# A quantised feed-forward phase with its transposes moved from TensorE to DMA and its output product run two tiles late

## What was changed

The last phase is called with crossbar=True, so that its branches "skew" run: hidden and input tiles are transposed by DMA (only tiles 0 and 1 of the input and the last tile of the hidden values stay on TensorE), ScalarE normalises the input and rounds half of h, and the output product of tile n - 2 runs in tile n. In it, y is evicted between the first gate and the first up eviction, the input step has two buffers, and the scale pair of the next tile comes behind the chain of h. The phase b_ changes too: its second input tile is transposed by TensorE, GpSimd rounds both halves of h, and the moments of the next input, the rows sent on to phase c_ and an eviction come later in the tile. Smaller parts: a barrier of all engines after phase a_ goes, the identity has its own semaphore and an earlier load there, the first ctx_lo goes from GpSimd to VectorE, and loads of phase c_ are issued at other tiles of b_.

The diff, cut to its core:

```diff
@@ -93,7 +93,6 @@
     nc.clear_and_free_semaphores(t.semaphores)
-    nc.all_engine_barrier()
...
@@ -253,9 +252,10 @@
                 sp.dma_start(ctx_raw[:, :, :], d["ctxT"][0]).then_inc(loaded["ctx"], 16)
+                sp.dma_start(ident[:, :], d["ident"]).then_inc(loaded["ident"], 16)
                 for c in range(NCH):
                     if c == 2:
-                        for dst, src in ((ident[:, :], d["ident"]), (bqk[:, 0, :], d["bq"]), (bqk[:, 1, :], d["bk"]),
+                        for dst, src in ((bqk[:, 0, :], d["bq"]), (bqk[:, 1, :], d["bk"]),
                                          (bv[:, :], row_bcast(d["bv"], D)), (bo[:, :], row_bcast(d["bo"], D))):
...
@@ -428,7 +428,7 @@
                         key_values().then_inc(full["kv"], 1)
-                pe.wait_ge(loaded["const"], 16 * 5)
+                pe.wait_ge(loaded["ident"], 16)
                 pe.wait_ge(init_done, 3)
...
@@ -713,12 +717,12 @@
         HELD.pop("softmax_attention")(t, lambda area, ident, up_free: ffn_program(
-            nc, d, t, width, biased, ternary, src, dst, w_scale, area, ident, up_free))
+            nc, d, t, width, biased, ternary, src, dst, w_scale, area, ident, up_free, crossbar=True))
         return
...
     ffn = ffn_program(nc, d, t, width, biased, ternary, src, dst, w_scale, [area[i] for i in range(4)], crossbar=True)
+    last_rows = t.sem("last_rows")
     store_last = HELD.pop("linear_attention")(ffn)
-    last_rows = t.sem("last_rows")
     HELD["ffn"] = t, ffn, lambda sp: store_last(sp, last_rows), last_rows
...
@@ -791,6 +796,11 @@
     LO = H2 // P
+
+    def x_step_of(n):
+
+        i = n % 2 if skew else 0
+        return x_steps[:, i:i + 1]
...
@@ -856,8 +866,7 @@
             sp.wait_ge(ln["xq"], n + 1)
-            if n > 1:
-                sp.wait_ge(full["up"], 2 * (n - 1))
+            sp.wait_ge(full["up"], 2 * (n - 1))
             sp.dma_start_transpose(xqT_of(n)[:, :, :], xq[:, :]).then_inc(turned["x"], 16)
...
@@ -888,8 +897,6 @@
                 sp.dma_start(out_t[NT - 1], y[:, :]).then_inc(stored, 16)
-            if n == 0:
-                turn_x(1)
             if skew and n + 3 < NT:
...
@@ -961,10 +968,10 @@
             if front:
-                if n > 0:
-                    pe.wait_ge(turned["x"], 16 * n)
+                if n > 1:
+                    pe.wait_ge(turned["x"], 16 * (n - 1))
                 else:
-                    pe.wait_ge(done["xqT"], 1)
+                    pe.wait_ge(done["xqT"], n + 1)
                 for half_no in range(2):
...
@@ -985,13 +992,21 @@
                         last_product(n - 2)
-            if late:
-                pe.wait_ge(lny["yn"], n - 1)
-                if front:
-                    pe.wait_ge(done["gate"], 2 * n + 2)
-                else:
-                    pe.wait_ge(done["ynT"], n - 2)
-                rows_T(n)
+                if n == 0:
+                    pe.wait_ge(done["gate"], 2)
+                    x_T(1)
+            if late and not mid:
+                crossbar_rows(n, front)
+
+        def crossbar_rows(n, front):
+            if n == 2:
+                pe.wait_ge(loaded["const"], 16)
+            pe.wait_ge(lny["yn"], n - 1)
+            if front:
+                pe.wait_ge(done["gate"], 2 * n + 2)
+            else:
+                pe.wait_ge(done["ynT"], n - 2)
+            rows_T(n)
...
@@ -1060,13 +1075,15 @@
         def crossbar_down(n, k):
-            front, mid, _, _, _ = parts(k)
+            front, mid, late, _, _ = parts(k)
             if mid and not skew:
...
                 last_product(n - 1)
+                if late:
+                    crossbar_rows(n, front)
             elif mid and not front:
...
@@ -1122,8 +1138,8 @@
                 act.wait_ge(ln["xq_f"], n + 1)
-                if k > 1 and crossbar:
-                    act.wait_ge(turned["x"], 16 * (n - 1))
+                if n > 2 and crossbar:
+                    act.wait_ge(turned["x"], 16 * (n - 2))
                 elif k > 0:
...
@@ -1161,26 +1177,28 @@
                         quantise_x(n + 1, 2)
+            if n == 0:
+                evict_xT(1)
             if skew and prep:
...
                 normalise_x(n + 2)
+            if front:
+                act.wait_ge(hs["inv"], n + 1)
+                for half_no in range(2):
+                    act.activation(hid(h, half_no), hid(h, half_no), ACT.Identity, bias=magic, scale=h_inv[:, :]).then_inc(hs["hq_f"], 1)
+                if skew and n < NT - 1:
+                    act.wait_ge(hs["hq_f"], 2 * n + 2)
+                    if n > 0:
+                        act.wait_ge(turned["hi"], 16 * n)
+                    act.activation(hid(hq, 1), hid(h, 1), ACT.Identity, bias=minus_magic).then_inc(hs["hq1"], 1)
             if late:
...
                 act.copy(flat(ynT), y_T).then_inc(done["ynT"], 1)
-            if front:
-                act.wait_ge(hs["inv"], n + 1)
-                for half_no in range(2):
-                    act.activation(hid(h, half_no), hid(h, half_no), ACT.Identity, bias=magic, scale=h_inv[:, :]).then_inc(hs["hq_f"], 1)
-                if not (skew and n == NT - 1):
-                    act.wait_ge(hs["hq_f"], 2 * n + 2)
-                    if n > 0:
-                        act.wait_ge(turned["hi"], 16 * n)
-                    act.activation(hid(hq, 1), hid(h, 1), ACT.Identity, bias=minus_magic).then_inc(hs["hq1"], 1)
             if skew and mid and not front:
...
@@ -1256,8 +1274,8 @@
             pool.wait_ge(ln["xq_f"], n + 1)
-            if k > 1 and crossbar:
-                pool.wait_ge(turned["x"], 16 * (n - 1))
+            if n > 2 and crossbar:
+                pool.wait_ge(turned["x"], 16 * (n - 2))
             elif k > 0:
...
@@ -1269,9 +1287,9 @@
             front, mid, _, _, prep = parts(n)
+            if n == 0:
+                rstd_of(ln, moments, var, rstd, 3)
             if skew:
-                if n == 0:
-                    rstd_of(ln, moments, var, rstd, 3)
                 if front:
...
@@ -1284,22 +1302,21 @@
                     pool.tensor_tensor(x_res[:, :], x_res[:, :], down_b[:, :], ALU.add).then_inc(res_ready, 1)
-            else:
-                if 1 <= n < NT - 1:
-                    round_x(n + 1, 2)
+            if front and not (skew and n == NT - 1):
+                for half_no in range(1 if skew else 2):
+                    pool.wait_ge(hs["hq_f"], 2 * n + half_no + 1)
+                    if n > 0:
+                        pool.wait_ge(turned["lo"], 16 * n)
+                        pool.wait_ge(turned["hi"], 16 * n)
+                    pool.tensor_tensor(hid(hq, half_no), hid(h, half_no), magic.unsqueeze(2).broadcast_to([P, 2, Q4]),
+                                       ALU.subtract).then_inc(hs["hq1" if half_no else "hq"], 1)
+            if n + 3 < NT:
+                rstd_of(ln, moments, var, rstd, n + 4)
+            if not skew:
+                if mid:
+                    rstd_of(lny, y_moments, y_var, y_rstd, n)
                 if prep:
-                    rstd_of(ln, moments, var, rstd, n + 3)
-            if front and not (skew and n == NT - 1):
-                pool.wait_ge(hs["hq_f"], 2 * n + 1)
-                if n > 0:
-                    pool.wait_ge(turned["lo"], 16 * n)
-                    pool.wait_ge(turned["hi"], 16 * n)
-                pool.tensor_tensor(hid(hq, 0), hid(h, 0), magic.unsqueeze(2).broadcast_to([P, 2, Q4]),
-                                   ALU.subtract).then_inc(hs["hq"], 1)
-            if skew and n + 3 < NT:
-                rstd_of(ln, moments, var, rstd, n + 4)
-            if not skew and mid:
-                rstd_of(lny, y_moments, y_var, y_rstd, n)
+                    round_x(n + 2, 2)
...
@@ -1364,20 +1381,24 @@
             dve.wait_ge(ln["max"], n + 1)
-            if k > 0:
-                dve.wait_ge(ln["dq"], n)
-            dve.tensor_scalar(x_step[:, :], x_max[:, :], Q_EPS, 1.0 / 127.0, ALU.max, ALU.mult).then_inc(ln["step"], 1)
+            if k > 0 and n > skew:
+                dve.wait_ge(ln["dq"], n - skew)
+            dve.tensor_scalar(x_step_of(n), x_max[:, :], Q_EPS, 1.0 / 127.0, ALU.max, ALU.mult).then_inc(ln["step"], 1)
             dve.wait_ge(ln["step"], n + 1)
-            dve.reciprocal(x_inv[:, :], x_step[:, :]).then_inc(ln["inv"], 1)
+            dve.reciprocal(x_inv[:, :], x_step_of(n)).then_inc(ln["inv"], 1)
         def dequant_x(n):
-            dve.tensor_scalar(x_dq[:, :], w_scale[:, 0:2], x_step[:, :], None, ALU.mult).then_inc(ln["dq"], 1)
+            dve.tensor_scalar(x_dq[:, :], w_scale[:, 0:2], x_step_of(n), None, ALU.mult).then_inc(ln["dq"], 1)
...
         def gate_up_biased(n, half_no, k):
+            gate_biased(n, half_no, k)
+            up_biased(n, half_no)
+
+        def gate_biased(n, half_no, k):
             if half_no == 0:
...
@@ -1471,8 +1493,8 @@
                 h_max_of(n, 0)
-            if prep:
-                x_moments(n + 2)
+            if n == 0:
```

(59 more changed lines are left out.)

## What the kernel has to compute

```python
def bit_linear(x, w, b):
    gamma_x = jnp.clip(jnp.max(jnp.abs(x), axis=-1, keepdims=True), 1e-05, None)
    scale_x = 127.0 / gamma_x
    x_dq = jnp.clip(jnp.round(x * scale_x), -128.0, 127.0) / scale_x
    ...
    gamma_w = jnp.clip(jnp.mean(jnp.abs(w)), 1e-05, None)
    w_dq = jnp.clip(jnp.round(w / gamma_w), -1.0, 1.0) * gamma_w
    ...
    return jnp.einsum('bsd,hd->bsh', x_ste, w_ste) + b
gate = jax.nn.silu(bit_linear(x, gate_w, gate_b))
val = bit_linear(x, val_w, val_b)
return bit_linear(gate * val, out_w, out_b)
...
x = x + _L0_xattn_ref(_layernorm(x, axis=-1), ctx_2048, ctx_2048, mask_BxS2_ff1, ...)
x = x + _L0_ffn_ref(_layernorm(x, axis=-1), L0_ffn_w_gate, L0_ffn_w_up, L0_ffn_w_down)
x = x + _L1_xattn_ref(_layernorm(x, axis=-1), ctx_2048, ...)
x = x + _L1_ffn_ref(_layernorm(x, axis=-1), L1_ffn_gate_w, L1_ffn_gate_b, ...)
```

## Baseline

| | before |
|---|---|
| median of 3 runs | 1745.42 us (1741.47 to 1747.82) |
| profiled execution | 1741.34 us, span 1739.6 us |
| busy: PE, DVE, ACT, POOL | 1650.6, 1262.3, 1048.1, 824.6 us |
| mean granted clock of TensorE | 0.987 |

### Its profile

The page is one execution under the profiler, slowest core; times in us unless marked ns, Lnnn a source line. Parts: engine busy times, 40 slices in busy tenths (PEclk is TensorE's granted clock), DMA queues, the critical chain, the costliest instruction groups (busy, mean ns, idle before and its releaser), DMA issues.

```text
span 1739.6 us, 28740 instructions
## 1 busy us (share of the span) xinstructions
PE 1650.6 (95%) x9720; PEld 1334.1 (77%) x9720; DVE 1262.3 (73%) x2775; ACT 1048.1 (60%) x2093; POOL 824.6 (47%) x886
## 2 busy tenths in 40 slices
PE   7999999689988999999999999999999999889997
PEld 6999989544457988888888888898888988744443
DVE  4333566577766777888778778787887877779996
ACT  4654455267756665666656656566675665556664
POOL 1111111244467364564545635536456364368886
PEclk9999999899999999999999999999999999999999
DMA  8754575657873212114121133221213212232121
GB/s 295 273 238 194 210 278 225 241 136 165 210 184 125 95 50 87 58 53 166 49 86 59 49 116 105 63 84 48 85 61 138 81 49 72 80 133 73 55 74 43
DMA packets 129896, 212.52 MB, mean 122 GB/s; under 512 B 44144, under 2 KB 77936, under 8 KB 125424
## 3 DMA queue, kind: packets, MB, share of 16 engines
q1 hardware_dynamic: 129776, 211.00, 36.4%
HBM read 157.23 MB, written 44.96 MB: 116 GB/s over the span
## 4 chain that ended last, share of the span: by engine, by line
PE 55%; DVE 10%; POOL 6%; issue 5%; ACT 3%; DMA 1%; DVEq 0%; SPq 0%; POOLq 0%; ACTq 0%
PE c_A L65 17%; PE c_D L65 9%; PE c_C L65 5%; PE c_B L65 5%; PE c_B L1817 3%; PE c_C L1817 3%; POOL d_h L1319 2%; PE c_C L1808 2%; PE c_D L1808 2%; PE c_A L1808 2%; PE d_ps L952 2%; PE c_B L1808 2%; DVE b_h L1402 1%; DMA b_hqT<-b_hq 1%; DVE d_up L1391 1%
## 5 line engine op out<-in xcount | busy, mean ns | idle before, releaser
L1984 ACT ACTIVATE c_probs<-c_probs,c_n_bias,c_q_scale 128x384 f32<-128x384 f32 (+1 forms) x256 | 192.5, 753 | 173.2 <-DVE c_n_bias L2252 171.5
L2123 POOL TENSOR_TENSOR c_k_sse<-c_k_ss,c_consts 128x2 f32<-128x2 f32 x64 | 12.6, 197 | 440.0 <-DVE c_k_ss L2207 439.9
L2263 DVE TENSOR_SCALAR c_probs<-c_probs,c_p_inv 128x384 f32<-128x384 f32 (+1 forms) x256 | 104.6, 451 | 4.5
L65 PE MATMUL c_D<-c_wq_hi,c_xnT_hi 128*128 128x512 f32 x256 | 105.7, 413 | 0.0
L65 PE MATMUL c_D<-c_wq_hi,c_xnT_lo 128*128 128x512 f32 x256 | 100.4, 392 | 0.0
L65 PE MATMUL c_D<-c_wq_lo,c_xnT_hi 128*128 128x512 f32 x256 | 99.8, 390 | 0.0
L2203 DVE TENSOR_TENSOR c_oT_lo<-c_A,c_oT_hi 128x512 fp32r<-128x512 f32 x64 | 44.2, 691 | 73.1 <-ACT c_oT_hi L1998 73.0
L65 PE MATMUL c_A<-c_probsT_hi,c_v_hi 128*128 128x512 f32 x224 | 89.0, 397 | 0.3 <-DVE c_probsT_lo L2203 0.3
L65 PE MATMUL c_A<-c_probsT_hi,c_v_lo 128*128 128x512 f32 x224 | 88.6, 395 | 0.0
L65 PE MATMUL c_A<-c_probsT_lo,c_v_hi 128*128 128x512 f32 x224 | 88.5, 395 | 0.0
L2111 POOL TENSOR_TENSOR c_q_rows<-c_q_a,c_q_b 128x512 f32<-128x512 f32 x64 | 83.0, 1297 | 6.9 <-POOL c_q_b L2107 3.8
(11 more groups left out here) (301 smaller groups left out, 5794.2 us busy)
## 6 DMA issues: line engine op xcount, KB each, us to landing
a_ffn_raw<-in_ffn_w SPq DMA_DIRECT2D x8, 3072.0 KB, 17.2
a_ffn_raw<-in_ffn_w SPq DMA_DIRECT2D x8, 2496.0 KB, 10.4
c_raw_xn<-xnT SPq DMA_DIRECT2D x64, 256.0 KB, 3.4
c_raw_ctx<-in_ctxT SPq DMA_DIRECT2D x32, 512.0 KB, 4.9
c_x_res<-xw SPq DMA_DIRECT2D x32, 512.0 KB, 3.7
xw<-c_y SPq DMA_DIRECT2D x32, 512.0 KB, 3.2
ffn_ternary<-a_ffn_out SPq DMA_DIRECT2D x4, 1536.0 KB, 15.2
ffn_ternary<-a_ffn_out SPq DMA_DIRECT2D x4, 1248.0 KB, 8.0
```

What stands on the lines that cost most here:

```text
L65: mm = pe.matmul(out, a, b, start=(k == 0), stop=(k == n - 1))
L1984: ins = act.activation(probs[:, u, j, 0:kb * P], probs[:, u, j, 0:kb * P], ACT.Exp, bias=n_bias[:, u, j:j + 1], scale=q_scale[:, u // 2, h ...
L2263: ins = dve.tensor_scalar(row, row, p_inv[:, u, j:j + 1], None, ALU.mult)
```

## Forecast, written ahead of the run

In the last phase it took TensorE, VectorE and GpSimd as near full, with their order of waiting making the rest. Savings of 20, 6, 5 and 1 us sum to 32, of which 30 kept: 1715 us, range 1700 to 1732.

## Measured

The kernel now needs 0.61% less time.

The changed kernel takes 1733.98 us (median of 5 runs, 1727.96 to 1736.09) against 1744.76 us before (median of 5 runs, 1741.47 to 1747.82): 0.9939 of before, 95% interval 0.9924 to 0.9954, so about 11 us faster. The profiled execution of the changed kernel took 1736.09 us, its slowest, and that of before 1741.34 us, so the two traces are only 5.3 us apart (spans 1734.3 and 1739.6 us).

A forecast was written before the change was run, and what follows sets the result against it.

The forecast's parts named there:

- The step that failed: First feed-forward phase: moving the input's moments, 0.68 us between two gated products, gives about 0.6 us over nine tiles, 5 us.
- its strongest danger: Last phase: three transposing transfers a tile on one in-order queue land late, 0.9 us more per tile, 1759 us; slower 0.03.
- The second input tile: First feed-forward phase: TensorE idles 9.5 us for its transposed input; with TensorE transposing it, about 6 us go.
- 12.3 to 11.0 us a tile: Last phase: transposes leave TensorE and the output product runs two tiles late; 1.3 us x 15 = 20 us saved.
- nothing at head and tail: Last phase: the tail after the last tile stays as it is; predicted difference 0 at both ends.
- VectorE's busy time: Last phase: 0.54 us of normalising goes to ScalarE, leaving VectorE about 10.6 us busy a tile.
- the waits between: Last phase: 0.4 us of waits left in a tile of 11.0 us.
- TensorE's, busy for the same share: Last phase: without 1.6 us of hidden and input transposes, TensorE is 10.0 us busy a tile.
- the 1 us forecast there: Start of the kernel: the missing barrier and the earlier identity give 1 us.

## Looking back

### Why the prediction was right in direction and too large

It forecast 1715 us (1700 to 1732) against 1745, and the kernel takes 1733.98 us, 0.9939 of before: faster, but by 11 us and not by 30. In the profiled executions the first feed-forward phase, behind its second tile, missed the forecast by 15 us, the tiles of the last phase by 6, and the head of the last phase (first gate eviction to first hidden step) by 4.

**The main cause: three reorders in the first feed-forward phase, meant as details, cost about 10 us together.** With the transposes of the normalised rows, the moments of the next input and the rounding of the second half of h put back as before, and everything else of the change kept, the kernel took 1721.22 us, 0.9880 of before. A tile's hidden step is the moment at which VectorE has found the step with which the hidden values h are rounded; the stretch from the first to the last one of that phase was then 151.1 us, against 163.5 us in the changed kernel and 158.7 us before.

**The step that failed.** The prediction read 0.68 us of moments on the chain between two gated products and took 5 us off for moving them behind. That gain did not come: VectorE's waits for the input's load grew from 0.5 to 14.5 us, and with the moments alone put back they fell to 2.3 us and the stretch to 158.2 us, 5.3 us less. For the input that they belong to, the moments were not moved behind anything: VectorE now takes those of tile n + 3 at the end of tile n, where it took those of tile n + 2 in the middle of tile n, so half a tile earlier, when their load has often not landed, and the next tile's products stand behind them. The other two reorders the prediction put at nothing, without a reason. The Trainium skill, "TensorE: Matmul & The Clock Gate", section "Architectural detail: the array is 16× 32×32, not 1× 128×128", states that VectorE's and ScalarE's queues are strictly first in, first out, and GpSimd's so on each of its cores. By that rule, the trace agrees: in the run with only the row transposes back GpSimd stood idle 3.97 us for the input's moments, with the moments of y, ready 1.8 us before them, behind them.

**How the row transposes cost time.** With moments and rounding back, putting the row transposes back as well took the stretch from 163.9 to 151.1 us, 12.8 us, the largest part that a single move gave. Behind the output product they close a loop through the in-order queue of transfers: hidden transposes, product, row transposes, eviction, row store, and only then the next hidden transposes. With moments and rounding put back, the queue waited 50.6 us for the evicted rows; with the issue of the row store moved behind the hidden transposes besides, TensorE's wait for these fell from 22.2 to 8.2 us and the stretch to 155.6 us, so 8.3 of the 12.8 us hang on the place of this one issue. (The kernel went from 0.9959 to 0.9888 of before, but two small operations of the last phase were moved in it too, which made its head 1.2 us shorter.) Of the 8.3 us, 5.5 lie in three of the 15 steps. At the start of two of these TensorE waited 2.7 and 4.9 us for the transposes and then ran its product at a granted clock of 0.63 (435.0 to 437.5 us) and 0.50 (482.5 to 485.0 us), so the loop cost waiting and clock together; how much is which is not shown. The other 4.5 us go with waits of the gate product for the evicted rows, 9.3 us in all, and were not tried. The prediction had named late transposes on an in-order queue as its strongest danger, but had looked for them in the last phase, where TensorE waited for the hidden ones once, 2.6 us in the tail; they came in the first.

**The three are not a sum.** The row transposes put back alone made the kernel slower, 1748.67 us: y's statistics stood on GpSimd behind the late moments, and TensorE waited 32.5 us for the normalised rows. The rounding alone gave nothing (0.9951; stretch 166.3 us in place of 163.5), and put back beside the moments it made the stretch longer, 163.9 us in place of 158.2. So with the rows behind the product no trace shows that the rounding on GpSimd costs anything. Whether it does with the rows ahead is not shown, since no run had moments and row transposes back without it.

**The second input tile: right.** TensorE idled 9.5 us for a transposed input whose transfer stood behind other waits of the queue, and 6 us were to go. TensorE now begins that tile at 341.95 us where it began at 350.73, and the step from the first to the second hidden step fell from 13.7 to 8.2 us, 5.5 us.

**The last phase: right in kind, half the size.** Its hidden and input transposes moved from TensorE to DMA, and its output product runs a tile later. The prediction forecast 12.3 to 11.0 us a tile, 20 us in 15 tiles, and nothing at head and tail. The 15 steps took 169.9 us in place of 183.8, 11.3 us each, 14.0 us saved. VectorE's busy time was sized rightly, 0.931 x 11.33 = 10.5 us a tile against 10.6 forecast; the waits between were 0.8 us and not 0.4. TensorE's, busy for the same share, came to 10.5 us too and was forecast at 10.0. The other term was left out: the first hidden step comes 14.2 us after the first gate eviction where it came after 10.6 us, and gives back 3.7 us. VectorE waits there 2.83 us for the load of tile 2, whose statistics stand between its evictions. That wait is not the cause by itself: with these statistics behind all four evictions, GpSimd waited for them ahead of its own products and the head took 14.8 us, and with GpSimd and ScalarE reordered as well it took 13.6 us. In the new order the whole scaling of tile 2 (normalise, maximum, step) stands ahead of VectorE's second maximum of tile 0, where it stood behind. In the last of these kernels VectorE stood 2.67 us idle in that scaling, and the second product of tile 0, ready at 1528.66 us, was taken up at 1531.74 us, 3.1 us late. The timeline shows this; a kernel with the scaling put behind again was not tried.

**Loads, barrier, identity.** The attention's weight loads, issued earlier, were no part: with them alone back the kernel took 0.9967 of before, no better than the changed one, and with the other three moves back the early loads left the stretch at 151.1 us as against 151.6 us without them. TensorE's first instruction came at 8.75 us in place of 12.23; the first hidden step of the first phase came 1.4 us earlier in the profiled execution of the change and 3.1 to 8.3 us earlier in those of the eight kernels built from it. The granted clock of TensorE between 230 and 345 us was 0.93 in the former and 0.94 to 0.99 in the latter, 0.96 before. So the 1 us forecast there seems too little, by an amount that one execution of each kernel does not fix.

### What to carry to other kernels

Before moving a small operation off the chain, ask what it waits for, which tile it now belongs to, and who stands behind it in the fixed order of its new place: here 0.68 us on the chain became 14.5 us of VectorE waiting for a load, and GpSimd, next in line, waited 22.5 us for those moments where it had waited 14.4. Write down, for each in-order queue of transfers, the loop from one critical issue to the next through every wait that stands ahead of it; a store that waits for a late eviction belongs behind the transfers that the next product needs. And undo reorders in groups as well as singly: one of three moves made things worse when undone alone, and all three together gave 0.6%.

### What the runs showed of the hardware

- A transposing transfer occupies the issuing sequencer longer than a plain one: the medians by line are 1.19 to 1.33 us against 0.34 to 0.57 us for loads and stores of 256 KB. Three a tile fit into an 11.3 us tile, and in the last phase between 1555 and 1700 us they landed 3.2 us (hidden halves, median) and 2.4 us (input) after issue, with no wait of TensorE for them, although the mean busy share of the DMA engines rose from 0.19 to 0.55.
- A long wait came with a lower clock: in the kernel with moments and rounding back TensorE stood idle for 4.85 us up to 481.31 us; its granted clock was 1.00 between 475 and 479 us and 0.50, the lower level of 1.2 GHz, from 480.0 to 485.0 us. The 12 matmuls of the output product took 5.7 us there (481.31 to 486.99), and in the kernel with the row store moved 13 of them took 2.97 us at 1.00.

Issues and landing of the hidden transposes in the last phase of the changed kernel, 1555 to 1700 us:

```profile
L877 SPq DMA_TRANSPOSE d_hqT<-d_hq x13: 1232/1232/1245, 1553.9 to 1690.3; - x13
L879 SPq DMA_TRANSPOSE d_hqT<-d_hq x13: 1317/1333/2194, 1555.2 to 1691.6; - x13
...
DMA to landing us min/median/max: 3.1/3.2/4.6
```
